# First head of the two mixture-of-experts attentions: the second half of the value gates as single steps between value tiles, the output gates later, the first scores earlier

## The edit

- `value_gates(f, 1)`, eleven operations in one piece in round 1, becomes eight pieces of one or two operations: two behind the leading value tiles, one in each of rounds 0 to 5 of slot 0, so the last stands ahead of tile 8, which is the first to use these gates.
- The largest of the output gates goes from round 0 to round 6, the output weights from round 4 to 10, GpSimd's two parts from 2 and 6 to 7 and 11, in its list of weight loads. The four `gt` go from rounds 9, 10, 13, 14 of slot 0 to rounds 14, 15 and, in slot 1, 2, 3; their stores and the first spread follow, into slot 1 (rounds 1, 2, 6, 7 and 4), and the turn of slot 0's context goes from round 1 to round 7 of slot 1.
- The first two scores go from behind the four leading value groups to between the second and the third, and ScalarE takes one exponential of a constant (`TOUCH`) right behind the second sigmoid.

```diff
--- before.py
+++ after.py
@@ -131,10 +131,12 @@
         for t2 in range(NT):
             h0, i = (0, t2 + 2) if t2 + 2 < NT else (1, t2 + 2 - NT)
             placed += [(t2, ("v", h0, i, 0)), (t2, ("v", h0, i, 1))]
-            if t2 in (0, 1, 4):
-                placed.append((t2, ("gate", ("om1", "v", "om2")[t2 // 2 + t2 % 2])))
-            if t2 in (9, 10, 13, 14):
-                placed.append((t2, ("gt", (9, 10, 13, 14).index(t2))))
+            if t2 < 6:
+                placed.append((t2, ("gate", t2 + 2)))
+            if t2 in (6, 10):
+                placed.append((t2, ("gate", "om1" if t2 == 6 else "om2")))
+            if t2 >= 14:
+                placed.append((t2, ("gt", t2 - 14)))
         return placed
     ahead, close = [], []
     if h + 1 < H:
@@ -159,9 +161,10 @@
         groups += close
         placed = [(k * 16 // len(groups), group) for k, group in enumerate(groups)]
     if n > 0:
-        placed = ([p for p in placed if p[0] < 1] + [(1, ("turn", n - 1))] + [p for p in placed if p[0] >= 1])
+        at = 7 if n == 1 else 1
+        placed = ([p for p in placed if p[0] < at] + [(at, ("turn", n - 1))] + [p for p in placed if p[0] >= at])
     if n == 1:
-        placed.append((0, ("twos", 1)))
+        placed += [(2, ("gt", 2)), (3, ("gt", 3)), (3, ("twos", 1))]
     for at, step in NORM_AHEAD.get(n, ()):
         placed.append((at, ("ln", step)))
     return sorted(placed, key=lambda p: p[0])
@@ -193,6 +196,8 @@
             banks[group] = group[2] % 2
     return banks
 
+
+SECOND_HALF = ((0,), (1,), (2,), (3,), (4, 5), (6, 7), (8, 9), (10,))
 
 NU = 16
 
@@ -262,6 +267,7 @@
         ONESB = sb("ONESB", 128, 128, BF16)
         VACC = sb("VACC", 128, 256, F32)
         UNIT = sb("UNIT", 128, 1, F32)
+        TOUCH = sb("TOUCH", 128, 1, F32)
         ROUTE = sb("ROUTE", 128, 1, F32)
         GNW = sb("GNW", 128, ND, F32)
         PSP = psr("psp", 128, 2048, F32)
@@ -574,9 +580,9 @@
                     pieces = [p for name in names for p in range(*P.groups[name])]
                     starts = {P.groups[name][0]: name for name in names}
                     for t2 in range(NT):
-                        if n == 0 and t2 == 2:
+                        if n == 0 and t2 == 7:
                             mask_largest(f)
-                        if n == 0 and t2 == 6:
+                        if n == 0 and t2 == 11:
                             output_gates(f)
                         for k, p in enumerate(pieces):
                             if (2 + k * 14 // len(pieces) if n > 1 else k * 16 // len(pieces)) == t2:
@@ -743,10 +749,12 @@
                     norm_tile(2 * f, i)
                     if i >= 4 and i % 4 < 3:
                         group(f, prologue_groups(i // 4 - 1)[i % 4])
-                for g in prologue_groups(3) + lead_groups():
+                for g in prologue_groups(3) + lead_groups()[:2]:
                     group(f, g)
                 scores(f, 0)
                 scores(f, 1)
+                for g in lead_groups()[2:]:
+                    group(f, g)
                 for n in range(NSL):
                     placed = slot_groups(n)
                     for t2 in range(NT):
@@ -1013,6 +1021,8 @@
                 evict_group(f, 2)
                 evict_group(f, 3)
                 sigmoid(f, 1)
+                act.wait_ge(S.const_in, 4)
+                act.e.activation(TOUCH[:, :], ONESB[:, 0:1], AF.Exp)
                 for n in range(NSL):
                     for t2 in range(NT):
                         r = SL(f, n) * NT + t2
@@ -1020,11 +1030,11 @@
                             keep_context(f, n - 1)
                         act.wait_ge(S.s_ps, r + 1)
                         S.es.on(act.e.activation(ES(r), BS[r % 2], AF.Exp, scale=SCALE_FFN))
-                        if n == 0 and t2 in (12, 13):
-                            store_gates(f, t2 - 12)
-                        if n == 1 and t2 in (1, 2):
-                            store_gates(f, t2 + 1)
-                        if t2 == (8 if n else 14):
+                        if n == 1 and t2 in (1, 2, 6, 7):
+                            store_gates(f, (1, 2, 6, 7).index(t2))
+                        if n == 1 and t2 == 4:
+                            spread_gates(f, 0)
+                        if n > 0 and t2 == (11 if n == 1 else 8):
                             spread_gates(f, n)
                         if f == 0 and n == NSL - 1:
                             if t2 in (2, 14):
@@ -1185,31 +1195,49 @@
                 dve.wait_ge(S.o_w, S.o_w.on(v.reciprocal(OM1, OM1)))
                 S.o_w.on(v.tensor_tensor(OM1, OM1, ROUTE[:, 0:1].to_broadcast([128, 128]), ALU.mult))
 
-            def value_gates(f, k):
-                dve.wait_ge(S.sig, f * 2 + k + 1)
-                if f == 0 and k == 0:
-                    dve.wait_ge(S.const_in, 4)
-                p, mk, ge = (b[:, :].rearrange("p (g e) -> p g e", e=8) for b in (
+            def value_gates(f, k, steps):
+
+                p, mk, ge = (b.rearrange("p (g e) -> p g e", e=8) for b in (
                     U1[:, k * 512:(k + 1) * 512], GSCR[:, 0:512], GSCR[:, 512:1024]))
                 m1, m2, w = (SC2[:, j * 64:(j + 1) * 64] for j in range(3))
                 m13, m23, w3 = (m.rearrange("p (g o) -> p g o", o=1) for m in (m1, m2, w))
-                dve.wait_ge(S.g_m1, S.g_m1.on(v.reduce_max(m13, p, AX.X)))
-                dve.wait_ge(S.g_eq1, S.g_eq1.on(
-                    v.tensor_tensor(mk, p, m13.to_broadcast([128, 64, 8]), ALU.is_equal)))
...
-                dve.wait_ge(S.g_gp, n)
-                S.vgate.on(v.tensor_tensor(GTM[:, k * 512:(k + 1) * 512].rearrange("p (g e) -> p g e", e=8), ge,
-                                        w3.to_broadcast([128, 64, 8]), ALU.mult))
+                for step in steps:
+                    if step == 0:
+                        dve.wait_ge(S.sig, f * 2 + k + 1)
+                        if f == 0 and k == 0:
+                            dve.wait_ge(S.const_in, 4)
+                        S.g_m1.on(v.reduce_max(m13, p, AX.X))
+                    elif step == 1:
+                        dve.wait_ge(S.g_m1, S.g_m1.n)
+                        S.g_eq1.on(v.tensor_tensor(mk, p, m13.to_broadcast([128, 64, 8]), ALU.is_equal))
+                    elif step == 2:
+                        dve.wait_ge(S.g_eq1, S.g_eq1.n)
+                        S.g_mk.on(v.scalar_tensor_tensor(mk, mk, NEG_BIG, p, ALU.mult, ALU.add))
+                    elif step == 3:
+                        dve.wait_ge(S.g_mk, S.g_mk.n)
+                        S.g_m2.on(v.reduce_max(m23, mk, AX.X))
+                    elif step == 4:
+                        dve.wait_ge(S.g_m2, S.g_m2.n)
+                        S.g_f.on(v.tensor_tensor(w, m1, m2, ALU.add))
+                    elif step == 5:
+                        S.g_ge.on(v.tensor_tensor(ge, p, m23.to_broadcast([128, 64, 8]), ALU.is_ge))
+                    elif step == 6:
+                        dve.wait_ge(S.g_f, S.g_f.n)
+                        S.g_f.on(v.tensor_scalar(w, w, 1e-9, None, ALU.max))
+                    elif step == 7:
+                        dve.wait_ge(S.g_ge, S.g_ge.n)
+                        S.g_gp.on(v.tensor_tensor(ge, ge, p, ALU.mult))
+                    elif step == 8:
+                        dve.wait_ge(S.g_f, S.g_f.n)
+                        S.g_f.on(v.reciprocal(w, w))
+                    elif step == 9:
+                        dve.wait_ge(S.g_f, S.g_f.n)
+                        S.g_f.on(v.tensor_tensor(w, w, ROUTE[:, 0:1].to_broadcast([128, 64]), ALU.mult))
+                    else:
+                        dve.wait_ge(S.g_f, S.g_f.n)
+                        dve.wait_ge(S.g_gp, S.g_gp.n)
+                        S.vgate.on(v.tensor_tensor(GTM[:, k * 512:(k + 1) * 512].rearrange("p (g e) -> p g e", e=8), ge,
+                                                w3.to_broadcast([128, 64, 8]), ALU.mult))
 
             def evict_gates(f, g):
                 dve.wait_ge(S.gt_ps, f * 4 + g + 1)
@@ -1271,7 +1299,12 @@
 
             def group(f, g):
                 if g[0] == "gate":
-                    {"om1": largest, "om2": output_weight, "v": lambda f: value_gates(f, 1)}[g[1]](f)
+                    if g[1] == "om1":
+                        largest(f)
+                    elif g[1] == "om2":
+                        output_weight(f)
+                    else:
+                        value_gates(f, 1, SECOND_HALF[g[1]])
                 elif g[0] in ("q", "k"):
                     evict_head(f, "qk".index(g[0]), g[1], g[2])
                 elif g[0] == "v" and g[3] == 1:
@@ -1290,9 +1323,11 @@
             def ffn(f):
                 layernorm(2 * f)
                 twos(0)
-                value_gates(f, 0)
+                value_gates(f, 0, range(11))
                 for g in lead_groups():
                     group(f, g)
+                    if g[3] == 1:
+                        value_gates(f, 1, SECOND_HALF[g[2]])
```

(6 more changed lines are left out.)

## The program it belongs to

```python
def get_sel_gate(x, w, route_scale):                 # per token and head: top 2 of 8 experts
    probs = jax.nn.sigmoid(einsum('bsd,ed->bse', x, w)).reshape(B, S, H, E)
    vals, idx = jax.lax.top_k(probs, 2)
    vals = vals / clip(vals.sum(-1, keepdims=True), 1e-09) * route_scale
    return (one_hot(idx, E) * vals[..., None]).sum(-2)

gate_v = get_sel_gate(x, sel_v_w, rs)
gate_o = get_sel_gate(x, sel_o_w, rs)
q = einsum('bsd,hpd->bhsp', x, q_w.reshape(H, P, D))
k = einsum('bsd,hpd->bhsp', x, k_w.reshape(H, P, D))
xv = einsum('bsd,hedp->bshep', x, v_w.reshape(H, E, D, P))
v = einsum('bshep,bshe->bhsp', xv, gate_v)
att = softmax(einsum('bhqp,bhkp->bhqk', q, k) * SCALE, axis=-1)
ctx = einsum('bhqk,bhkp->bqhp', att, v)
weighted = ctx[:, :, :, None, :] * gate_o[..., None]
out = einsum('bshep,hepd->bsd', weighted, o_w.reshape(H, E, P, D))
```

## Baseline

| | us |
|---|---|
| median of 3 runs | 2903.13 (2901.86 to 2903.23) |
| profiled execution | 2902.91 |
| its span, slowest core (core 3) | 2901.3 |
| TensorE busy | 2819.8 (97%) |
| VectorE busy | 1585.1 (55%) |
| ScalarE busy | 875.0 (30%) |
| GpSimd busy | 400.6 (14%) |

### One profiled run, no edit

How to read it: one execution, slowest core, us unless ns; L and a number is a source line. 1 busy time by engine, 2 the same in 40 slices (tenths; PEclk the granted TensorE clock), 3 DMA queues, 4 the chain that set the end, 5 groups by cost and what they waited for, 6 DMA issues and landing times.

```text
span 2901.3 us, 51262 instructions; the slowest of 8 cores (2897.5 to 2901.3 us)
## 1 busy us (share of the span) xinstructions
PE 2819.8 (97%) x17548; PEld 1479.3 (51%) x17548; DVE 1585.1 (55%) x3894; ACT 875.0 (30%) x1489; POOL 400.6 (14%) x666
## 2 busy tenths in 40 slices
PE   6899999999999999998999889999999999999998
PEld 5445555555555555545665544555555555555554
DVE  5764545455554545457776676454545455554533
ACT  4122222222222222345663412222222222222232
POOL 1411111111111010300201041111111111100000
PEclk8999999999999999999999999999999999999999
DMA  7343333333323230730413044323333332322124
GB/s 163 59 64 66 59 59 66 59 66 59 49 56 58 51 59 30 100 69 1 43 18 41 7 68 70 55 56 66 59 59 66 59 66 50 54 54 50 35 68 146
DMA packets 147658, 172.77 MB, mean 60 GB/s; under 512 B 61904, under 2 KB 135120, under 8 KB 139216
## 3 DMA queue, kind: packets, MB, share of 16 engines
q0 software_dynamic: 132224, 84.98, 24.5%
q10 hardware_dynamic: 14320, 81.37, 7.6%
q1 hardware_dynamic: 864, 3.15, 0.4%
HBM read 245.47 MB, written 8.91 MB: 88 GB/s over the span
## 4 chain that ended last, share of the span: by engine, by line
PE 91%; DVE 4%; issue 2%; DMA 2%; ACT 1%; ACTq 0%; DVEq 0%; POOL 0%; POOLq 0%
PE psp L604 74%; PE pbt L604 8%; PE psb L604 8%; DMA X<-x 1%; PE psp L674 0%; PE pbt L616 0%; DVE ARN L1406 0%; DMA WA<-wk_t 0%; ACT QH L1084 0%; DVE VACC L1242 0%; DVE XN L1156 0%; DVE ARN L1256 0%; DMA WA<-wv_t 0%; DVE VACC L1135 0%; DVE VACC L1136 0%
## 5 line engine op out<-in xcount | busy, mean ns | idle before, releaser
L1266 DVE SCALAR_TENSOR_TENSOR X<-psp,RCS,X 128x512 f32<-128x512 f32 x512 | 383.1, 750 | 668.0 <-PE psp L604 667.5
L1022 ACT ACTIVATE CTXH<-psb 128x512 bf16<-128x512 f32 x512 | 306.1, 599 | 853.6 <-PE psb L604 853.0
L1022 ACT ACTIVATE EXPT<-psb 128x512 bf16<-128x512 f32 x512 | 305.3, 598 | 824.1 <-PE psb L604 823.1
L604 PE MATMUL psp<-WA,XN 128*128 128x512 bf16 (+1 forms) x2048 | 418.0, 354 | 6.5 <-DVE VACC L1242 6.3
L604 PE MATMUL psp<-WB,ARN 128*128 128x512 bf16 x1792 | 420.4, 381 | 3.7 <-DVE ARN L1256 2.9
L1242 DVE SCALAR_TENSOR_TENSOR VACC<-psp,GTM,VACC 128x128 f32<-128x128 f32 x1536 | 420.3, 343 | 2.4 <-DVE VACC L1242 1.8
L604 PE MATMUL psp<-ARN 128*128 128x512 bf16 x1536 | 364.2, 380 | 1.3 <-DVE ARN L1256 0.9
L1239 DVE TENSOR_SCALAR VACC<-psp,GTM 128x128 f32<-128x128 f32 x512 | 173.7, 348 | 315.5 <-PE psp L604 302.9
L604 PE MATMUL psp<-ARN,XN 128*128 128x512 bf16 x1280 | 299.9, 381 | 6.7 <-DVE VACC L1242 6.5
L604 PE MATMUL psp<-WB,XN 128*128 128x512 bf16 x1280 | 299.1, 379 | 0.0
L604 PEld LDWEIGHTS psp<-WA,XN 128*128 128x128 bf16 x2048 | 199.3, 98 | 176.8 <-issue 12.1
(11 more groups left out here) (157 smaller groups left out, 2545.3 us busy)
## 6 DMA issues: line engine op xcount, KB each, us to landing
ARN<-gsc ACTq DMA_DIRECT2D x64, 1024.0 KB, 5.1
WA<-fv POOLq DMA_DIRECT2D x96, 128.0 KB, 4.3
WB<-fo POOLq DMA_DIRECT2D x96, 128.0 KB, 4.1
ARN<-fo POOLq DMA_DIRECT2D x96, 128.0 KB, 4.2
ARN<-fv POOLq DMA_DIRECT2D x80, 128.0 KB, 4.4
WB<-fv POOLq DMA_DIRECT2D x80, 128.0 KB, 4.4
WA<-fo POOLq DMA_DIRECT2D x64, 128.0 KB, 4.2
y<-X ACTq DMA_DIRECT2D x16, 512.0 KB, 7.6
```

The source lines that it names most:

```text
L604: return pe.e.matmul(out, lhsT, rhs, start=start, stop=stop, skip_group_check=True)
L1022: S.es.on(act.e.activation(ES(r), BS[r % 2], AF.Exp, scale=SCALE_FFN))
L1266: S.o_ev.on(v.scalar_tensor_tensor(x, PSB[BANK["o", n, j]], RC(n)[:, j // 2:j // 2 + 1], x, ALU.mult, ALU.add))
```

## Expected

TensorE was taken to bound the kernel; 9.0 us off the first FFN and 9.2 off the second made 18.2, so 2903.1 - 18.2 + 1.2 for small new stalls = 2886.1 us, range 2881.5 to 2894.0.

## Timing with the edit

New time over old: 0.9935, so faster.

The changed kernel takes 2884.08 us (median of 6 runs, 2883.38 at the fastest), the kernel before 2902.45 us beside it: a ratio of 0.9935, 95% interval 0.9924 to 0.9947, or 18.4 us less. The profiled execution took 2883.38 us.

A forecast was written before the change was run, and what follows sets the result against it.

The forecast's parts named there:

- The early scores: Head 0 of each FFN: the third score's wait of 1.90 us for the first exponential, held by a 1.28 us table load, goes.
- The step that failed: Value gates of tiles 8 to 15 as one piece on VectorE free no bank, so TensorE idles 4.88 us in the first FFN.
- The slow matmuls: After that idle time, 16 matmuls take 5.86 us instead of 3.61; 2.25 us goes in the first FFN, about 2.3 in the second.
- The room for the pieces: The gate pieces fit VectorE's gaps between tiles, such as the 2.13 us that it waited for TensorE.
- The output gates: They reach memory later, but slot 0's context turn moves back too and the first output group stays, so no wait was added.
- The small new stalls: An allowance of 1.2 us in all, taken off the gain.
- the stall behind the output weights: The output weights stay in one piece, now in round 10, so their stall of 1.32 us was left as it is.
- The way to the other side: Late output gates make VectorE or ScalarE wait in slot 1; TensorE stalls about 10 us in each FFN, time near 2905 us.

## Afterwards

### Why the prediction came out, and where one of its steps did not

The forecast was 2886.1 us (2881.5 to 2894.0); the measured time is 2884.1 us, 18.4 us below 2902.5.

- **The main cause** of the gain is the long piece of value gates on VectorE, cut into single steps. With the scores early in both kernels, cutting the piece alone took the time from 2898.5 to 2883.0 us, and the two stretches, one in each FFN from the first leading value group on, from 1346.8 to 1333.0 us, 13.8 us less (against the kernel before beside each, 5.7 and 19.7 us less, so 14.0 us). TensorE's wait of 4.9 to 5.0 us for a bank, and the 16 matmuls behind it in 4.9 to 6.6 us instead of 3.6, go with it in both FFNs.
- **The early scores** were forecast at 1.90 us in each FFN. With the first two scores put back behind the four leading groups, exactly this wait came back and the stretches were longer by 2.04 and 1.96 us. The change also brings the load of the exponential's table forward; that half was not needed. Without the early load, and the scores still early, the time was 2883.7 us (one run) and no score waited, because the leading groups between the scores cover load and exponential.
- **The step that failed** is the cause of the wait of 4.88 us. The prediction put all of it, and of the slow matmuls behind it, down to the length of the piece. With the piece whole again in its old round and only the output gates kept late, the wait was 2.50 us in the first FFN and 2.85 us in the second, and the kernel took 2890.7 us, not the 2898 that the forecast's reason asks for. Of the 2.38 us that the first wait lost, 1.87 belong to GpSimd's masking, which ran beside the piece before: an addition took 1.40 us instead of 0.23, and a store of VH 1.00 instead of 0.30. The other 0.5 us came from the new code of the piece, which waits for fewer of its own results. With the reduction for the masking back ahead of the piece, but GpSimd held until the piece was done, the wait stayed at 2.50 and 2.63 us, so it was not the queue on VectorE. The sum came out all the same because cutting the piece takes the whole wait away, whatever made it long.
- **The slow matmuls** went on every core only with the pieces. With the value gates in pieces and the output gates early no core had them. With the value gates whole and the output gates late they stayed on three of the eight cores in the first FFN and on one in the second, after the same wait as on the others; the slowest core took 5.30 and 4.89 us for its 16 matmuls, 3.0 us more than at full speed.
- **The room for the pieces** was read from a gap of 2.13 us in which VectorE waited for TensorE. That gap was made by the score's wait, which the change takes away. The pieces fit all the same: behind each of the six pieces in slot 0 of the first FFN VectorE still waited 0.15 to 0.74 us for TensorE.
- **The output gates** were given no gain and no loss of their own. With all of their move undone the kernel took 2883.0 us, as fast as with it (2884.1), and by the stretches 1.2 us better. With the value gates whole the stretches go from 1346.8 to 1339.8 us with the move, 7.0 us, of which about 1.0 belongs to the new code of the gates; the two remedies overlap.
- **The small new stalls** were taken at 1.2 us in all, and the stall behind the output weights as staying. Measured in the first FFN is 1.03 + 0.26 us behind the output weights, for 1.32 + 0.33 before, and a new wait of 1.01 us in slot 1, behind the transposes that now take places in the rotation of the banks: 0.65 us more in the first FFN, 0.93 in the second, 1.6 in all.
- **The way to the other side**, that late gates would hold the first turned context, did not come: slot 1 shows no wait of TensorE but that of 1.01 us. VectorE goes from the reciprocal straight into the gated context in slot 1 of the changed kernel:

```profile
165.55 0.39 PE L680 MATMUL psp<-IDT,GOTM 128*128 128x128 bf16 x4
...
167.60 0.17 DVE L1277 RECIPROCAL RCS<-LNS 128x4 f32<-128x4 f32 x1
167.69 2.46 DVE L1284 TENSOR_TENSOR ARN<-psp,ARN 128x1024 bf16<-128x1024 bf16 x4
```

What the runs leave open: the 1.2 us of the gain that lie outside of the two stretches were not traced to a cause; the part between them, which holds the untouched linear attention, varies by 2.9 us between the cores of the trace before. Most of the kernels have one to four runs and one trace, and differences of a us or two rest on the stretches. Why the matmuls behind one and the same wait are slow on some cores and not on others stays open too.

### What to carry to other kernels

A short block on an engine that is half idle can still stop the busiest one, if it is the only one that frees the busiest engine's buffers: look at the longest piece between two releases, not at the busy share, and cut it to the room that one round leaves. Before blaming a block's length, compare its instructions with the same ones elsewhere in the trace; an addition that took 1.40 us where its twins took 0.23 was waiting for a neighbour. Read the stall on all cores and not on one, since the time is that of the slowest: here one core showed none of the slow matmuls that another had. And put the parts of a change in and out one by one, for the worth of a remedy depends on which others are in place.

### What the runs showed of the hardware

VectorE was held up beside GpSimd. The addition of 128x64 took 1.40 us, from 93.66 to 95.06, and ended with GpSimd's product (92.31 to 94.98); with GpSimd idle it took 0.23 us. The Trainium skill, page "SBUF — State Buffer", section "Who interferes with whom", says that a VectorE instruction with two inputs in SBUF contends with a GpSimd instruction that reads SBUF, and that the port pair they share is an exclusive lock. The addition agrees with that. Other instructions of the trace before agree less well: the store of VH ended at 90.57 us in the middle of GpSimd's scalar operation, and a comparison of two SBUF inputs at 91.27 us took its usual 0.69 us beside it.

TensorE's granted clock fell behind every wait of 4.87 to 5.00 us at this place, on all eight cores and in both FFNs: the ten microseconds that hold the slow matmuls had 0.74 in the first FFN of the kernel before, with matmuls at 1.2 and at 2.4 GHz. Behind waits of 2.50 to 2.85 us it fell on some cores and not on others. With the value gates whole and the output gates late, the ten microseconds around the end of the wait of 2.5 us had 0.83 on the slowest core and 1.00 on core 3. Behind the wait of 1.86 us at the output weights, with the value gates in pieces and the output gates early, the 16 matmuls took 3.61 us on every core. The price differs too: the same wait of 4.88 us cost 2.25 us more in one run and 2.75 us in another (5.86 and 6.36 us for 16 matmuls of 3.61). So halving the wait halved its price only in part: on the slowest core 2.49 us of wait and 1.69 us of slow matmuls were left, of 4.88 and 2.25 us.
